# First block of a two-block kernel: the experts and the attention in one program

**Trace summary.** One profiled execution on the slowest core, in us unless ns is written; L12 is line 12 of the kernel. 1 busy time (PEld: TensorE's weight loads), 2 busy tenths in 40 slices (PEclk: granted clock), 3 DMA queues, 4 the chain that ended last, 5 costly groups with the idle time before them and its releaser, 6 DMA issues. The chain is left out here.

```text
span 1718.4 us, 46248 instructions
## 1 busy us (share of the span) xinstructions
PE 1442.6 (84%) x18593; PEld 869.5 (51%) x18593; DVE 1014.2 (59%) x1262; ACT 914.5 (53%) x1569; POOL 1327.0 (77%) x1304
## 2 busy tenths in 40 slices
PE   2227962779999999999999999999999999289793
PEld 2216850235555555555555555555555555144582
DVE  4632336667666666666666766666666640688354
ACT  1202323656666666666666666666666566147452
POOL 5463333679999999999999999999999999357054
PEclk7558986989999999999999999999999999589997
DMA  4213021110010101010101001010101000222212
GB/s 140 86 45 84 26 72 37 36 23 22 22 24 17 27 19 27 19 26 20 24 20 26 21 19 27 18 26 19 27 17 25 4 2 2 91 79 72 70 41 97
DMA packets 60966, 64.38 MB, mean 37 GB/s; under 512 B 11723, under 2 KB 54099, under 8 KB 60244
## 3 DMA queue, kind: packets, MB, share of 16 engines
q1 hardware_dynamic: 56150, 51.91, 11.4%
q0 software_dynamic: 4608, 9.51, 1.6%
HBM read 22.37 MB, written 15.88 MB: 22 GB/s over the span
## 5 line engine op out<-in xcount | busy, mean ns | idle before, releaser
L1189 POOL TENSOR_TENSOR prob_low<-prob 128x512 f16<-128x512 f32 x1024 | 1049.8, 1054 | 63.6 <-ACT prob L1149 48.6
L1149 ACT ACTIVATE prob<-ps 128x512 f32<-128x512 f32 x1024 | 605.1, 598 | 397.6 <-PE ps L1067 396.4
L1232 DVE TENSOR_REDUCE top<-ps 128x1 f32<-128x2048 f32 x256 | 586.2, 2290 | 220.3 <-PE ps L1093 220.0
L1010 PEld LDWEIGHTS ps<-values,prob 128*128 128x128 bf16 x4096 | 383.9, 97 | 211.7 <-POOL prob_low L1189 71.9
L1010 PE MATMUL ps<-values,prob 128*128 128x65 f16 x4096 | 485.6, 194 | 2.3 <-POOL prob_low L1189 1.6
L1012 PE MATMUL ps<-values,prob 128*128 128x64 f16 x4096 | 483.1, 195 | 0.0
L1013 PE MATMUL ps<-values,prob_low 128*128 128x65 f16 x4096 | 480.4, 193 | 0.0
L1012 PEld LDWEIGHTS ps<-values,prob 128*128 128x128 bf16 x4096 | 384.9, 98 | 92.3 <-issue 11.1
L1067 PE MATMUL ps<-q_row,k_low 65*128 65x512 f16 x1024 | 391.9, 383 | 0.0
L1066 PE MATMUL ps<-q_stack,k_stack 128*128 128x512 f16 x1024 | 389.3, 380 | 1.3 <-ACT prob L1149 1.2
L1013 PEld LDWEIGHTS ps<-values,prob_low 128*128 128x128 f16 x4096 | 384.2, 99 | 0.0
(11 more groups left out here) (334 smaller groups left out, 1981.9 us busy)
## 6 DMA issues: line engine op xcount, KB each, us to landing
f_rows<-sorted SPq DMA_DIRECT2D x2, 2080.0 KB, 10.8
f_w_raw<-in_f_w SPq DMA_DIRECT2D x8, 512.0 KB, 3.8
q_row<-k_stack SPq DMA_DIRECT2D x64, 64.0 KB, 1.9
q_upper<-k_stack SPq DMA_DIRECT2D x64, 64.0 KB, 2.0
k_low<-q_stack SPq DMA_DIRECT2D x64, 64.0 KB, 2.1
k_stack<-k_stack SPq DMA_DIRECT2D x64, 64.0 KB, 1.9
q_stack<-q_row SPq DMA_DIRECT2D x64, 64.0 KB, 1.9
yT<-in_f_w SPq DMA_DIRECT2D x12, 288.0 KB, 2.8
```

The costliest lines, as they stand in the source:

```text
L1010: pe.matmul(o, buf(prob_high, j), v[:, 0:OW], start=(mt == 0 and j == 0), stop=False, skip_group_check=True)
L1149: act.activation(blk(prob, u % PBUF), unit_bank(u), ACT.Exp).then_inc(exp_done, 1)
L1189: pool.tensor_tensor(blk(prob_low, u % PBUF), blk(prob, u % PBUF), blk(prob_high, u % PBUF), ALU.subtract).then_inc(low_done, 1)
L1232: dve.reduce_max(top[:, at:at + 1], ps[:, M_BANK:M_BANK + NB, :].rearrange("p b w -> p (b w)"), AX_X).then_inc(max_taken, 1)
```

**Old kernel.**

| what | us |
|---|---|
| median of 3 runs | 1722.55 (1720.78 to 1724.65) |
| the profiled execution, its time | 1720.12 |
| the profiled execution, its span | 1718.4 |
| TensorE busy | 1442.6 (84%) |
| VectorE busy | 1014.2 (59%) |
| ScalarE busy | 914.5 (53%) |
| GpSimd busy | 1327.0 (77%) |

**Computes.**

```python
xn = _layernorm(x)
# attention of the first block (s)
Q, K, V = heads(xn @ Wq.T + bq), heads(xn @ Wk.T + bk), heads(xn @ Wv.T + bv)
w = softmax(einsum('bnhd,bmhd->bhnm', Q, K) * SCALE * adaptive_scale)
s = layernorm(xn + einsum('bhnm,bmhd->bnhd', w, V).reshape(B, N, D_all) @ Wo.T + bo)
# experts of the first block (f); its own attention has one batch row per token
x1 = _ln(xn + (value projection of xn) @ out_w.T + out_b, ln1_g, ln1_b)
topv, topi = top_k(softmax(x1 @ gate_w.T + gate_b), 2)
for e in range(8):
    moe += combine[:, e:e+1] * (relu(x1 @ w1[e].T + b1[e]) @ w2[e].T + b2[e])
f = _ln(x1 + moe, ln2_g, ln2_b)
x = x + s * silu(f)
# second block: causal attention and gated experts, the same scheme
```

**Modification.** The first three programs of the block become one, without barriers between them; buffers of the experts lie in those that the attention uses later. Eighteen of the 32 units of values and the first head's projections are put between the norm, the router's steps and the expert weights; fourteen units and 14 of the first head's 16 maxima (each in two halves of 128x1024) into the stretch of the scatter; the second head's projections between expert tiles. The sum of the copies and the second norm become 31 steps that VectorE takes one every eight units from the first head on (`GATE_AT`); the Silu goes to the program that ends the block. The router chooses by logits, in fewer steps, and sets its constants ahead, in both blocks; the experts' bias is one matmul of 512 columns instead of four of 128, the hidden tiles use three banks instead of four, and the experts' numbers are scaled on VectorE. Functions that are only renamed or cut in parts are left out below.

```diff
+        self.step(dve, dve.scalar_tensor_tensor(out=self.eq[:, :], in0=self.lg[:, :], scalar=0.0, in1=self.order[:, :],
+                                                op0=ALU.is_ge, op1=ALU.mult))
+        self.lowest(dve, self.one)
+        self.step(dve, dve.scalar_tensor_tensor(out=self.rest[:, :], in0=self.one[:, :], scalar=-BIG, in1=self.lg[:, :],
+                                                op0=ALU.mult, op1=ALU.add))
+        self.step(dve, dve.tensor_reduce(m[:, :], v(self.rest), AX_X, ALU.max))
+        self.step(dve, dve.tensor_tensor(v(self.eq), v(self.rest), each(m[:, :], E0), ALU.is_ge))
         self.step(dve, dve.tensor_tensor(self.eq[:, :], self.eq[:, :], self.order[:, :], ALU.mult))
-        self.step(dve, dve.tensor_reduce(m[:, :], v(self.eq), AX_X, ALU.max))
-        self.step(dve, dve.tensor_tensor(v(out), v(self.eq), each(m[:, :], E0), ALU.is_ge))
-
-    def scalar(self, act, logits_steps):
-        act.wait_ge(self.sem, logits_steps)
+        self.lowest(dve, self.two)
...
-V_BANKS = (2, 3)
+V_BANKS = (6, 7)
+V_RING = 3
+V_EARLY = 18
+EARLY = 14
+EMPTY_BY_POOL = 2600
+EMPTY_SET = 3
+SECOND_HEAD_AT = {8: 0, 14: 1, 20: 2, 26: 3}
+LATE_WEIGHTS_AT = {7: 6, 11: 7}
+TAILS_AT = 4
...
+GATE_STEPS = [("sum", 0), ("add", 0), ("sum", 1), ("add", 1), ("sum", 2), ("add", 2), ("sum", 3), ("add", 3), ("start y", 0),
+              ("stats", 0), ("stats", 1), ("stats", 2), ("stats", 3), ("mean", 0), ("mean", 1), ("mean", 2), ("mean", 3),
+              ("variance", 0), ("root", 0), ("apply", 0), ("apply", 1), ("apply", 2), ("apply", 3),
+              ("scale", 0), ("scale", 1), ("scale", 2), ("scale", 3), ("shift", 0), ("shift", 1), ("shift", 2), ("shift", 3)]
+GATE_AT = {divmod(12 + 8 * _n, STEPS): _what for _n, _what in enumerate(GATE_STEPS)}
+ROOT_AT = divmod(12 + 8 * GATE_STEPS.index(("variance", 0)) + 2, STEPS)
...
+            def units_of_values(a, b):
+                for u in range(a, b):
+                    t, half = divmod(u, 2)
+                    if u == 0:
+                        pe.wait_ge(added, R1_ADDED + NB)
+                        pe.wait_ge(v_part, 2)
+                        pe.wait_ge(v_bias_moved, 16)
+                    if half == 0 and t % TPB == 0:
+                        pe.wait_ge(x0_ready, LOW + t // TPB + 1)
+                    out = bank(V_BANKS[u % 2])
+                    ge(pe, v_high, min(u - 1, V_EARLY))
+                    ge(pe, v_late, u - 1 - V_EARLY)
+                    x_high, x_low = xn_high[:, t * P:(t + 1) * P], xn_low[:, t * P:(t + 1) * P]
+                    pe.matmul(out, x_high, blk(wv_part[0], half), start=True, stop=False)
+                    pe.matmul(out, x_high, blk(wv_part[1], half), start=False, stop=False)
+                    pe.matmul(out, x_low, blk(wv_part[0], half), start=False, stop=False)
+                    pe.matmul(out, all_ones[:, :], blk(v_bias, half), start=False, stop=True).then_inc(v_mm, 1)
 
...
+            def half_of_maximum(i):
+
+                nt, mb = i // 2, i % 2 * 2
+                if i == 0:
+                    pe.wait_ge(k_doubled, NB * 16)
+                if i == 1:
+                    pe.wait_ge(moved, CT_MOVED + NB)
+                if i > 1:
+                    pe.wait_ge(max_taken, half_taken(i - 2))
+                q, at = slice(nt * P, (nt + 1) * P), half_banks(i)
+                pe.matmul(bank(at), q_row[0][0:HD, q], blk(k_stack[0], mb)[0:HD, :], start=True, stop=True)
+                pe.matmul(bank(at + 1), q_upper[0][HD:P, q], blk(k_stack[0], mb + 1)[HD:P, :], start=True,
+                          stop=True).then_inc(max_mm, 1)
...
+                projection(0, n)
+            units_of_values(0, 4)
...
+            gates(NB - 1).then_inc(multiplied, 1)
+            units_of_values(10, 14)
+            places.tensor_totals(pe, totals_out, sorter)
+            places.tensor_ranks(pe, ranks_out, counts_out, sorter)
+            units_of_values(14, V_EARLY)
...
+            units_of_values(V_EARLY, V_EARLY + 2)
...
+            for i in range(2 * EARLY):
+                half_of_maximum(i)
+                if V_EARLY + 2 + i < VALUE_UNITS:
+                    units_of_values(V_EARLY + 2 + i, V_EARLY + 3 + i)
+            pe.wait_ge(added, BASE_ADDED + NB)
+            job(("N", 0, 0))
...
+            turn(0)
+            for j in range(TILES):
+                if j % 2 == 0 and j // 2 + 1 < PAIRS:
+                    turn(j // 2 + 1)
+                hidden(j)
+                if j in SECOND_HEAD_AT:
+                    projection(1, SECOND_HEAD_AT[j])
+                if j >= LATE:
+                    out(j - LATE)
+            for j in range(TILES - LATE, TILES):
+                out(j)
+
+            for h in range(H):
                 for k in range(STEPS):
-                    if h >= 0:
-                        scores(h * STEPS + k)
+                    scores(h * STEPS + k)
...
+                    if (h, k) == ROOT_AT:
+                        norm2.scalar(act)
...
+            units_of_values(10, V_EARLY)
+            pool.wait_ge(empty_step, EMPTY_SET + 16)
+            pool.wait_ge(x_second, 16)
+            pool.wait_ge(sorter.sem, Sorter.SLOTS)
+            for n in range(2 * NT):
+                i, t = divmod(n, NT)
+                pool.indirect_dma_start(K.sorted0, bass.IndirectOffsetOnAxis(sorter.slot[:, n:n + 1], 0),
+                                        records(record[i])[:, t, :], None).then_inc(scattered, 16)
...
+            def half_of_maximum(i):
+                at = half_banks(i)
+                dve.wait_ge(max_mm, i + 1)
+                dve.reduce_max(halves[:, i:i + 1], ps[:, at:at + 2, :].rearrange("p b w -> p (b w)"), AX_X).then_inc(max_taken, 1)
+
+            def whole_maxima(a, b):
+                dve.wait_ge(max_taken, half_taken(2 * b - 1))
+                dve.tensor_reduce(top[:, a:b], halves[:, 2 * a:2 * b].rearrange("p (q two) -> p q two", two=2), AX_X,
+                                  ALU.max).then_inc(max_taken, 1)
+
+            def units_of_values(a, b):
+                for u in range(a, b):
+                    dve.wait_ge(v_high, u + 1)
+                    dve.tensor_tensor(value(u, HD + 1), by_head(bank(V_BANKS[u % 2])), value(u, 0),
+                                      ALU.subtract).then_inc(v_late, 1)
...
+            for i in range(2 * EARLY):
+                half_of_maximum(i)
+                if V_EARLY + 2 + i < VALUE_UNITS:
+                    units_of_values(V_EARLY + 2 + i, V_EARLY + 3 + i)
+                if i in LATE_WEIGHTS_AT:
+                    expert_weights(LATE_WEIGHTS_AT[i])
+                if i == NT - 1:
+                    whole_maxima(0, NT // 2)
...
+            def gate(step, b):
+                four = range(b * TPB, (b + 1) * TPB)
+                if step == "sum":
+                    dve.wait_ge(z_loaded[b % 2], b // 2 * 32 + 32)
+                    dve.tensor_tensor(z(b, 0), z(b, 0), z(b, 1), ALU.add).then_inc(late_step, 1)
+                elif step == "add":
+                    dve.wait_ge(late_step, summed(b))
+                    dve.tensor_tensor(blk(base, b), blk(base, b), z(b, 0), ALU.add).then_inc(late_step, 1)
...
+                elif step == "scale":
+                    dve.wait_ge(x2_step, NT)
+                    dve.tensor_tensor(tokens(base, b), tokens(base, b), spread(K.row("ln2_g"), TPB), ALU.mult).then_inc(x2_step, 1)
+                else:
+                    dve.wait_ge(x2_step, NT + b + 1)
+                    dve.tensor_tensor(tokens(base, b), tokens(base, b), spread(K.row("ln2_b"), TPB), ALU.add).then_inc(K.x2_ready, 1)
...
+                    if (h, k) in GATE_AT:
+                        gate(*GATE_AT[h, k])
...
+            for b in range(NB):
+                act.wait_ge(K.x2_ready, b + 1)
+                act.activation(blk(K.g0, b), blk(K.g0, b), ACT.Silu).then_inc(g_ready, 1)
...
-                load_and_normalise(nc, K)
-                gate_of_first_block(nc, K)
-                K.values = a.enter_context(nc.sbuf_tensor("values", [P, NT * H * VW], F16))
-                attention_of_first_block(nc, K)
+                first_block(nc, K)
```

More of the change, by code:

```diff
@@ L194, in vector @@
[L194 to L200, removed]
@@ L210, in pick, with scalar @@
-        self.step(dve, dve.tensor_tensor(v(out), v(self.eq), each(m[:, :], E0), ALU.is_ge))
-    def scalar(self, act, logits_steps):
-        act.wait_ge(self.sem, logits_steps)
+        self.lowest(dve, self.two)
+    def scalar(self, act):
+        act.wait_ge(self.sem, self.LOGITS)
         act.activation(self.pr[:, :], self.lg[:, :], ACT.Exp).then_inc(self.ex, 1)
     LOGITS = E0 + 3
[L219 to L270, removed]
@@ L273, in blk @@
+    CHOSEN = LOGITS + 3 + 4 + 2
 def blk(t, b):
@@ L868, in attention_of_first_block @@
         some = lambda n, w, dt=F32, c=2: [sb(f"{n}{s}", w, dt) for s in range(c)]
-        q_stack, k_stack, q_row, k_low = (some(n, N, F16, SETS) for n in ("q_stack", "k_stack", "q_row", "k_low"))
```

(183 more changed lines are left out.)

921 lines of the change are left out of this document (430 added, 491 removed).

**Forecast.** The prediction took the heads to be bound by TensorE (326.5 of 334 us), GpSimd close behind. 105 us gained, 5 lost to sum and Silu, 3 back from the router: 1722.5 - 103 = 1619.5; predicted 1619 us, range 1592 to 1650.

**Outcome.** Run time went down by 5.3%.

The changed kernel takes 1631.66 us (median of 4 runs, 1622.35 to 1636.12), the kernel before 1721.66 beside it: a ratio of 0.9468, 95% interval 0.9425 to 0.9511. The forecast was 1619 in 1592 to 1650. The profiled execution took 1631.76 us, with a span of 1630.0.

The account below looks back on a forecast made before the run.

Parts of the forecast that it names:

- The heads begin 105 us earlier: Before the heads: tiles begin at 158 us and end at 261, where heads begin instead of 366; 105 us gained.
- The work moved ahead of the tiles delays them by 10 us: Scatter stretch ahead of the tiles: moved work makes the tiles begin 10 us later, at 158 us.
- VectorE in the scatter: Scatter stretch: half maxima (32 us), value parts and expert weights (12 us) give VectorE some 47 us where 40 were idle.
- The sum and the norm in the heads, and the later Silu, cost 5 us: Copies' sum and norm (33 us) go into the first four heads, where VectorE has room; with later Silu, 5 us.
- the length of these steps (33 us): Between tiles and heads: the copies' sum and the norm take 33 us, to be moved into the first four heads.
- VectorE slowing GpSimd's subtraction: Heads, in the slower case (1732 us, slower 0.02): norm's VectorE work slows GpSimd's subtraction, 1049.8 us, by 4 per cent.
- The shorter router gives 3 us back in the second block: Second block: the router's fewer steps give 3 us back.

**Why the forecast was right, and which terms were off.**

The kernel became 90 us faster, 1721.66 to 1631.66 us, because what stood between the expert tiles and the heads (114.7 us from the last tile's product to the first scores) is gone from there. With the tiles 12.1 us shorter and begun 18.1 us later, the heads begin 108.7 us earlier; they last 25.6 us longer, and what follows them is 5.3 shorter. The forecast had this right in direction and nearly in size; its largest miss, the cost of the norm in the heads, was in part made up by other terms that were off the other way.

1. **The heads begin 105 us earlier.** They begin 108.7 us earlier, and that the forecast is so near is partly luck: its points of time before were edges of windows. The tiles before were put at 148 us and began at 137.6; after, they were put at 158 and began at 155.7. The heads before were put at 366 us and began at 356.9; after, they were put at 261 and began at 248.2, since the tiles took 92.5 us, with the second head's projections among them, where the forecast had 95 and 8 more (104.6 measured before). That the bias became one matmul of 512 columns instead of four was read in the change and not priced; the stretch has 106 fewer weight loads (1200 to 1094), busy 86.08 to 70.43 us. Which part of the 12 us is the bias was not tried alone.

2. **The work moved ahead of the tiles delays them by 10 us.** The delay is 18.1 us, and VectorE in the scatter, which the forecast priced, is only 7.5 of it: the first sorted rows had landed at 148.2 us, and the half maxima held the tiles to 155.7. The scatter itself begins 9.1 us later, at 99.5 for 90.4 us. The router's first step waits for TensorE, which has values between its transposes at half clock: it begins at 75.0 us, for 69.1; from there to the slots the router takes 17.5 us, for 20.4, so they are ready at 92.5 us, for 89.5. And GpSimd, which issues the scatter, still has four units of values then:

```profile
92.44 1.13 POOL L1202 TENSOR_TENSOR values<-prob_space,values 128x512 f16<-128x512 f32 x1 [6.32 <-ACT values L1109]
94.37 1.12 POOL L1202 TENSOR_TENSOR values<-prob_space,values 128x512 f16<-128x512 f32 x1 [0.80 <-ACT values L1109]
96.30 1.12 POOL L1202 TENSOR_TENSOR values<-prob_space,values 128x512 f16<-128x512 f32 x1 [0.80 <-ACT values L1109]
98.22 1.13 POOL L1202 TENSOR_TENSOR values<-prob_space,values 128x512 f16<-128x512 f32 x1 [0.80 <-ACT values L1109]
99.52 1.94 POOL L1259 DMA_INDIRECT sorted<-set,a_wo  x1 [0.17 <-issue]
```

   This is the timeline of GpSimd in the changed kernel (start, duration, what it waited for). So 3 us of the delay are the later router, 6 the values on GpSimd, 1.5 the scatter and its first load, and 7.5 the halves; this is read from the traces, and no run moved the four units. With the half maxima put behind the tiles the kernel took 1651.6 us, 20 more: the move pays in spite of the delay.

3. **The sum and the norm in the heads, and the later Silu, cost 5 us, for VectorE has room there.** This is the term that was mis-sized. The heads lengthened by 25.6 us, from 1104.1 to 1129.7. With the steps left out, and the loads of the copies and the root with them, they took 1111.1 and the kernel 1614.5 us: so 18.6 us go with the steps, and most of the other 7.0 is a stall at the first head's unit 8. VectorE was 63% busy in the heads (694.85 of 1104.1 us), and that share says nothing of the cost: TensorE waits for each maximum in order, VectorE works in order, and a step ahead of a maximum counts when the maximum is late for it. The largest stalls are 4.1 and 5.0 us at the starts of the second and fourth heads, where a step and a later head's weights kept VectorE for 4.4 and 6.4 us ahead of a maximum, and 5.1 us where ScalarE loads the root's table and then the exponential's again, 1.28 us each.

   Two things make them so long. First, VectorE's steps have operands in SBUF, which GpSimd is reading: with GpSimd's subtraction halved, the steps cost 4.8 us, the splits of keys and queries took 692 ns each instead of 1412, and the two stalls at starts of heads were 1.4 and 0.8 us. Second, TensorE's clock fell to 1.2 GHz behind each of the three stalls, for 13.3 us in all, where without the steps it stayed at 2.4 GHz from the second head on; with the subtraction halved it did not fall either. At the switch of the table TensorE waited 1.4 us for ScalarE and the stall was 5.1 us; in two runs in which the clock stayed up the wait was the same and the stall 2.3 us. TensorE was busy 12.4 of the 13.3 us, so the clock may account for some 6 of the 18.6 us, half of that busy time; this is an estimate, and no run held the clock alone. The forecast took the length of these steps (33 us) from a stretch where GpSimd was busy 2.3 us, and its sum has no term for the clock in the heads. It named the contention only the other way round, as VectorE slowing GpSimd's subtraction, which went from 1054 to 1068 ns.

   The page "SBUF — State Buffer" of the Trainium skill says under "Who interferes with whom" that a VectorE instruction with two SBUF inputs contends with a GpSimd instruction that reads SBUF, and in its summary of rules for kernel authors that the second to issue blocks until the first is done. The trace agrees on the contention. It shows more on the wait: the split behind the stall at unit 8 took 6.53 us while GpSimd, late from issuing the copies, ran 12 subtractions of 1 us without a gap, so it waited for about six of them. With the scores held back until the copies had landed, GpSimd had gaps and the split took 0.96 us; the stall was gone, but the heads had begun 6 us later and the kernel took 1631.0 us, as long as before that edit.

4. **The shorter router gives 3 us back in the second block.** From the last scores to the end the kernel is 5.3 us shorter (257.4 to 252.1), with the later Silu, which the forecast had in its 5 us, included. No run splits this term.

With the sum and the norm done in a row ahead of the heads the kernel took 1646.8 us. So spreading them gains 15 us where the forecast, 33 less 5, had 28.

**What to carry to other kernels.**

Work put into an engine's idle share is free only if nothing in order behind it is awaited: ask which instruction comes next on that engine, and who waits for it. Take the duration of a VectorE instruction with SBUF operands from a stretch in which GpSimd is as busy as it will be at the new place. Read the granted clock behind every stall of TensorE: here a wait of 1.4 us cost 2.3 us where the clock stayed up and 5.1 where it fell. Where work fills a stretch ahead of a long transfer, look for the engine that issues the transfer, and ask what on it could wait: here, by the trace, four units of values held the scatter back by 6 us.

**What the hardware showed that was not expected.**

A VectorE instruction can be kept waiting over several GpSimd instructions: 6.53 us for one of 0.69, until GpSimd had no subtraction left; four more splits in the heads took 3.2 us. Others got in after one subtraction though the next stood ready: a sum of the same size, begun at 294.50 us beside four subtractions without a gap, took 0.85 us. What decides between the two is not shown.

A TensorE that the trace counts as busy all the time can stay at 1.2 GHz. In the changed kernel, from 60 to 70 us, with value matmuls of 512 columns at 0.63 us each:

```profile
60.00:70.00 10.00, 10.00 (x31) 4.85 (x31) 0.07 (x1) 4.84 (x9) 5.48 (x5) 0.50 0.19 53
```

From 50 to 120 us the granted clock is 0.50 in all slices of 10 us but one (0.67); it fell to this after the slice from 40 to 50 us, in which TensorE was busy 2.8 us. Over the same kernel's tiles it is 0.97. Matmuls put into that stretch are paid at half clock.
